# Cross-attention and feed-forward on one core: three value tiles per group, another order of the last group and of the opening, large weights loaded in halves

## The chip, the core and the metric

The kernel runs on one core of a Trainium2 chip. The metric is the device time of one execution in microseconds; less is better. Before the change it is 421.91 us (median of 3 runs, 421.12 to 422.31).

## What is computed

For 16 batches of 100 rows with 512 features, and 361 context rows per batch, cut to what matters:

```python
x = x + xattn(layernorm(x), ctx, mask)
x = x + ffn(layernorm(x))

def xattn(h, m, mask):             # 16 heads of 32
    h = rmsnorm(h) * norm_w
    q, k, v = h @ wq.T, m @ wk.T, m @ wv.T
    a = softmax(where(mask, q k^T * 32**-0.5, -inf)); a = nan_to_num(a)
    return sigmoid(h @ wg.T) * ((a v) @ wo.T)

def ffn(x):
    thought = layer_norm(x)[:, -1, :] @ agg_w + agg_b     # last row of each batch
    for _ in range(4):
        t = gelu(layer_norm(thought) @ d1_w + d1_b)       # 512 to 2048
        thought = thought + (t @ d2_w + d2_b)             # 2048 to 512
    return layer_norm(x + sigmoid(x @ gate_w + gate_b) * (thought @ bc_w + bc_b))
```

The mask marks the padding at a batch's end as allowed, so only keys of the last quarter (TAIL = 90 of 361) can count. The kernel looks at the head of the mask at run time and takes the tail path when nothing in it is set, as with these inputs; another path (full_part) handles the rest and does not run here.

## The kernel before

Matmuls are in fp32, most of them as three products of a rounded high part and a low rest (weights high with data high, high with low, low with high). ScalarE makes the high part of everything, DVE or GpSimd the low part by a subtraction.

The 16 batches go in four groups of four: each_group (L304) runs the body for group 0, twice in a hardware loop, and for the last group. A group computes, on TensorE: turn_x (L461, transposes of the four normalised row blocks), project_q, project_g, project_k and project_v (L475 to L499, all through project, L442, which writes one of the banks ps_mm in turn), per batch batch_scores (L553), turn_half (L578, transposes of half of the probabilities) and mix_batch (L592), then project_o and turn_back (L607), which stand in the next group's body. Values have one tile per batch: 90 context columns as the stationary operand, 512 columns of wv moving, 4 x 3 matmuls. ScalarE copies a tile out (keep_v, L974), exponentiates (raise_half), copies turned probabilities (keep_half); DVE subtracts the maxima (shift_half, L1372), sums and inverts (invert_half, L1386), normalises rows (normalise, L1279, and normalise2, L1429, for the second half of the network); GpSimd divides the probabilities (divide_half, L1789), makes low parts (split_ctx_low L1757, split_low L1765) and takes roots (rstd_of, rstd1_of, thought_rstd), each by a power.

Every engine's program is written out by hand in its order; semaphores tie them. Two places matter. In group 0 the high parts of wo are made ahead of the next group's key copies (L1085), and GpSimd's low parts of wo follow its last division. In the last group the second half of the network begins: turn_x2(0, b) between the projections, gate(0, m) (the feed-forward gate of group 0's rows, 12 matmuls each), then project_o and turn_back of the last group (L726 to L743). Behind it come gate(1, 0..2), turn_thought(0), the agg product, gate(1, 3) and four think steps (L866 to L883), whose idle time on TensorE is filled with the gates of groups 2 and 3 (gate_products, L792).

SP issues all DMAs in order. After the context of the last group: fg; then, when group 3's g and gate 0 are done, d1 (4 MB into w_arena, over the wq and wg parts and x2a); two bias rows; when all rows of x are updated, their last rows into the stage, agg, d2 (4 MB into kv_arena) and bc (L405 to L418):

```python
            sp.wait_ge(done["g"], KD * NG)
            sp.wait_ge(done["fg"], KD)
            load_w("d1", d1)
            ...
            sp.wait_ge(x1_ready, B)
            sp.dma_start(last_row, x[L - 1:L, :, :]).then_inc(last_row_loaded, 16)
```

## Time and profile before

| | us |
|---|---|
| median of 3 runs | 421.91 |
| profiled execution, its own time | 422.25 |
| its span, first to last instruction | 420.4 |
| TensorE busy | 369.8 (88%) |
| DVE busy | 268.4 (64%) |
| ScalarE busy | 170.6 (41%) |
| GpSimd busy | 112.4 (27%) |
| mean granted clock | 0.941 |

The span has these parts: opening to 37.4 us, group 0 to 97, groups 1 and 2 to 161.7 and 226.5, the last group to 290, the opening of the thought to 312.3, four thought steps to 374, the output stage to 420.4. A busy share is an average over all of them. The chain of waits is read backwards from the last instruction; a time in brackets behind an instruction is how long its engine was idle ahead of it, with what ended that.

### The profile page before, as it was taken

The page shows a single profiled execution, that of the slowest core. Times are in us where ns is not written, and L with a number is a line of the kernel's source. Part 1 is how long each engine was busy: PE and PEld are TensorE (multiplying, and loading weights), DVE is VectorE, ACT ScalarE, POOL GpSimd, SP SyncE. Part 2 cuts the span into 40 slices and gives each one's busy share as a digit, 9 for nine tenths or more (in the row PEclk, how much of TensorE's full clock was granted, in tenths as well). Part 3 has the DMA queues.
Part 4 walks back from the last instruction along what each step waited for, and adds up shares of the span by engine and source line. Part 5 has one row for each costly group of instructions (what it writes and reads, how often), then busy time and mean ns, then how long its engine had stood idle before and what let it go on. Part 6 is the DMA issues. An engine that isn't in the chain of part 4 may idle for free.

```text
span 420.4 us, 7962 instructions
## 1 busy us (share of the span) xinstructions
PE 369.8 (88%) x3026; PEld 283.9 (68%) x3026; DVE 268.4 (64%) x519; ACT 170.6 (41%) x364; POOL 112.4 (27%) x112
## 2 busy tenths in 40 slices
PE   1979999999999999999999998799879999975451
PEld 0667867699779789779789877699835455453230
DVE  1475999706998255999253999922665265137996
ACT  1264646432544432354331355541122212129892
POOL 1101445311443020434020343710010000006874
PEclk9989999999999999999999999999999999995555
DMA  6964004000010000002000002007790000100333
GB/s 223 321 153 103 0 12 162 1 2 2 2 39 32 2 2 0 0 0 70 0 0 0 2 2 101 0 2 298 271 418 24 2 0 2 41 0 19 100 87 108
DMA packets 6562, 27.36 MB, mean 65 GB/s; under 512 B 1158, under 2 KB 1286, under 8 KB 5246
## 3 DMA queue, kind: packets, MB, share of 16 engines
q1 hardware_dynamic: 6526, 26.90, 18.7%
q8 instruction: 21, 0.34, 0.3%
q14 instruction: 15, 0.12, 0.1%
HBM read 23.58 MB, written 3.28 MB: 64 GB/s over the span
## 4 chain that ended last, share of the span: by engine, by line
PE 63%; DVE 23%; ACT 6%; issue 6%; ACTq 0%; POOL 0%; DMA 0%; DVEq 0%; POOLq 0%
PE ps_mm L456 39%; PE ps_heads L852 3%; PE ps_heads L828 3%; PE ps_heads L588 3%; DVE probs_t L1391 3%; PE ps_mm L800 3%; DVE probs_t L1381 3%; ACT c_arena L1226 3%; DVE kv_arena L1383 2%; ACT kv_arena L1235 2%; PE ps_pv L602 2%; DVE normed L1285 2%; PE ps_heads L574 2%; DVE normed L1436 1%; DVE probs_t L1396 1%
## 5 line engine op out<-in xcount | busy, mean ns | idle before, releaser
L1794 POOL TENSOR_TENSOR kv_arena<-kv_arena,probs_t 100x720 f32<-100x720 f32 x32 | 45.2, 1414 | 89.9 <-DVE probs_t L1396 88.7
L1010 ACT ACTIVATE kv_arena<-kv_arena 100x720 f32<-100x720 f32 x32 | 25.6, 801 | 64.3 <-DVE kv_arena L1383 64.3
L456 PE MATMUL ps_mm<-c_arena,wkv_arena 128*128 128x360 f32 x128 | 42.3, 472 | 0.0
L1762 POOL TENSOR_TENSOR ctx_l<-c_arena,ctx_h 128x360 fp32r<-128x360 f32 x16 | 14.2, 895 | 75.4 <-ACT ctx_h L988 75.4
L456 PEld LDWEIGHTS ps_mm<-c_arena,wkv_arena 128*128 128x128 f32 x128 | 23.5, 192 | 11.5 <-issue 0.9
L951 ACT ACTIVATE t_arena<-ps_mm,half_gate_b 128x400 f32<-128x400 f32 x16 | 9.5, 593 | 52.3 <-PE ps_mm L456 29.7
L1381 DVE TENSOR_REDUCE probs_t<-ps_heads 100x8 f32<-100x720 f32 x32 | 28.8, 902 | 2.9 <-PE ps_heads L574 2.7
L1019 ACT ACTIVATE kv_arena<-ps_heads 90x800 f32<-90x800 f32 x32 | 26.6, 833 | 8.9 <-PE ps_heads L588 8.8
L1404 DVE SCALAR_TENSOR_TENSOR t_arena<-t_arena,ps_mm 128x400 f32<-128x400 f32 x16 | 9.1, 569 | 32.3 <-PE ps_mm L456 32.3
L1383 DVE TENSOR_TENSOR kv_arena<-ps_heads,probs_t 100x720 f32<-100x720 f32 x32 | 29.0, 907 | 1.1
L588 PE MATMUL ps_heads<-ident,kv_arena 100*90 100x100 f32 x256 | 27.7, 251 | 2.1 <-DVE kv_arena L1383 2.1
L588 PEld LDWEIGHTS ps_heads<-ident,kv_arena 100*90 100x90 f32 x256 | 23.8, 124 | 7.8 <-issue 4.5
L1391 DVE TENSOR_REDUCE probs_t<-kv_arena 100x8 f32<-100x720 f32 x32 | 28.6, 893 | 0.0
L1878 POOL TENSOR_TENSOR x<-x,w_arena 100x512 f32<-100x512 f32 (+1 forms) x16 | 20.4, 1273 | 24.8 <-DVE ps_mm L1714 24.6
L456 PE MATMUL ps_mm<-wv_h,ctx_h 128*90 128x512 f32 x64 | 26.1, 408 | 0.0
L456 PE MATMUL ps_mm<-wv_h,ctx_l 128*90 128x512 f32 x64 | 25.6, 401 | 0.0
L456 PE MATMUL ps_mm<-x_h,wq_h 128*128 128x400 f32 x64 | 22.9, 358 | 3.0 <-DVE x_l L1293 2.8
L456 PE MATMUL ps_mm<-wv_l,ctx_h 128*90 128x512 f32 x64 | 25.1, 392 | 0.0
L1293 DVE TENSOR_TENSOR x_l<-ps_tr,x_h 128x400 fp32r<-128x400 f32 x13 | 7.5, 573 | 26.0 <-ACT x_h L938 26.0
L456 PE MATMUL ps_mm<-x_h,wg_h 128*128 128x400 f32 x64 | 23.5, 368 | 0.0
L456 PE MATMUL ps_mm<-x_l,wq_h 128*128 128x400 f32 x64 | 22.7, 354 | 0.0
L456 PE MATMUL ps_mm<-x_h,wq_l 128*128 128x400 f32 x64 | 22.6, 353 | 0.0
(192 smaller groups left out, 892.9 us busy)
## 6 DMA issues: line engine op xcount, KB each, us to landing
w_arena<-in_d SPq DMA_DIRECT2D x1, 4096.0 KB, 13.3
kv_arena<-in_d SPq DMA_DIRECT2D x1, 4096.0 KB, 15.0
out<-kv_arena SPq DMA_DIRECT2D x16, 200.0 KB
c_arena<-in_ctx_tail SPq DMA_DIRECT2D x4, 720.0 KB, 6.0
x<-in_x SPq DMA_DIRECT2D x1, 2400.0 KB
wkv_arena<-in_wk SPq DMA_DIRECT2D x1, 1024.0 KB, 5.3
a_arena<-in_wq SPq DMA_DIRECT2D x1, 1024.0 KB, 10.5
stage<-in_wv SPq DMA_DIRECT2D x1, 1024.0 KB, 10.3
```

Of the source, the lines that this page charges most:

```text
L456: mm = pe.matmul(bank[0:rows, 0:cols], lhs, rhs, start=(n == 0), stop=(n == len(mats) - 1))
L588: t = pe.transpose(ps_heads[0:TAIL, 2 * k + j, m * L:(m + 1) * L], tail_probs[:, b % 2, k, col:col + TAIL], ident[0:L, 0:L])
L800: mm = pe.matmul(ps_mm[m % 2][:, 0:GL], lhs, rhs, start=(j == 0), stop=(j == parts_of_gate - 1))
L828: mm = pe.matmul(ps_s[32 * j:32 * j + 32, 0, :], th_t[:, k, :], d1[:, k, j * D:(j + 1) * D], start=(k == 0), stop=(k == KD - 1))
L1010: act.activation(w, w, ACT.Exp, scale=SCALE).then_inc(raised, 1)
L1019: act.activation(tail_turned[:, 2 * k:2 * k + 2, :, :].rearrange("p j m n -> p j (m n)"), ps_heads[0:TAIL, 2 * k:2 * k + 2, 0:GL], ACT.Cop ...
L1381: dve.tensor_reduce(mx, heads, AX_X, ALU.max).then_inc(maxed, 1)
L1383: dve.tensor_tensor(tail_probs[:, b % 2, k, :].rearrange("p (j m n) -> p j m n", j=2, m=KD), heads, mx.unsqueeze(3).to_broadcast([L, 2, KD ...
L1391: dve.tensor_reduce(sm, tail_probs[:, b % 2, k, :].rearrange("p (h n) -> p h n", h=8), AX_X, ALU.add).then_inc(summed, 1)
L1762: pool.tensor_tensor(ctx_l[c % 2][:, :, 0:rows], raw, ctx_h[c % 2][:, :, 0:rows].bitcast(F32), ALU.subtract).then_inc(ctx_low_made, 1)
L1794: pool.tensor_tensor(w, w, inv, ALU.mult).then_inc(divided, 1)
L1878: pool.tensor_tensor(row, row, beta_row[:, :], ALU.add).then_inc(x_biased, 1)
```

## The change

- Values of four batches come in three tiles of up to 128 context columns: tile 0 has batch 0 and the last 26 keys of batch 1, tile 1 the first 64 keys of batches 1 and 2, tile 2 the last 26 of batches 2 and 3 and the first 64 of batch 3 (ctx_pieces, with a few columns unused). A tile's copy becomes two or three (7 per group for 4), the split of the context 6 pieces for 4.
- In groups 1 to 3 the place of the fourth value tile is taken by the first gate projection; in group 0 key projections of group 1 move between the last rows' softmax steps, and the wo split behind them (ScalarE: after keep_k(n, 3)).
- Opening: 6 warming matmuls for 8, two key tiles ahead of the first rows, a variance and root for each row, wq's split in two pairs.
- Last group: project_o ahead of most of gate 0, turn_x2(1, b) between its tiles; the DVE's and ScalarE's orders follow, normalise2(0, 0) and (0, 1) stand behind shift_half(g, 3, ...), the others behind both invert_half.
- normalise2 becomes a scalar_tensor_tensor with the root as a broadcast second input.
- d1 and d2 are loaded in halves, agg when the last project_o is done.
- Of statistics1 of the last group, batch 1 moves into think(0), batches 2 and 3 into think(1); their root follows thought_rstd(2).

```diff
+EARLY = 64
+LATE = TAIL - EARLY
...
-HEAT = 8
+HEAT = 6
...
-        self.v_tiles = len(self.chunks) if full else GB
+        self.v_tiles = 3
...
+        def ctx_pieces(geo, c, split):
+
+            if geo.full:
+                first, rows = geo.chunks[c]
+                raw = ctx_t[:, 0:KD * M].rearrange("p (k n) -> p k n", k=KD)
+                return [(split[:, :, 0:rows], raw[:, :, first:first + rows])]
+            raw = ctx_t[:, 0:KD * TKEYS].rearrange("p (k n) -> p k n", k=KD)
+            if c == 0:
+                return [(split[:, :, 0:96], raw[:, :, 0:96]), (split[:, :, 96:P], raw[:, :, TAIL + EARLY:TAIL + 96])]
+            if c == 1:
+                return [(split[:, :, :].rearrange("p k (b n) -> p k b n", b=2),
+                         raw[:, :, TAIL:3 * TAIL].rearrange("p k (b n) -> p k b n", b=2)[:, :, :, 0:EARLY])]
+            return [(split[:, :, 0:EARLY].rearrange("p k (b n) -> p k b n", b=2)[:, :, :, LATE:32],
+                     raw[:, :, 0:2 * (32 - LATE)].rearrange("p k (b n) -> p k b n", b=2)),
+                    (split[:, :, 0:EARLY].rearrange("p k (b n) -> p k b n", b=2)[:, :, :, 0:LATE],
+                     raw[:, :, 2 * TAIL:4 * TAIL].rearrange("p k (b n) -> p k b n", b=2)[:, :, :, EARLY:TAIL]),
+                    (split[:, :, EARLY:P], raw[:, :, 3 * TAIL:3 * TAIL + EARLY])]
+
+        VALUE_ROWS = [[(0, 0, 0, TAIL), (96, 1, EARLY, LATE)],
+                      [(0, 1, 0, EARLY), (64, 2, 0, EARLY)],
+                      [(0, 2, EARLY, LATE), (32, 3, EARLY, LATE), (64, 3, 0, EARLY)]]
+        VALUE_COPIES = 7
+        COPIED = [2, 4, 7]
+        COMPLETE = [1, 3, 5, 7]
...
+                sp.wait_ge(done["g"], KD * NG)
+                load_part("d1", d1, 2, 4)
+                sp.wait_ge(mix_kept, full.group_units * NG if geo.full else B)
+                load_part("d2", d2, 0, FS // 2)
+
             branch(sp, lambda: attend(tail), lambda: attend(full))
 
-            sp.wait_ge(done["g"], KD * NG)
-            sp.wait_ge(done["fg"], KD)
-            load_w("d1", d1)
             sp.wait_ge(low_made["fg"], KD)
             sp.wait_ge(hid_zeroed, 3)
             for dst, name in ((thought, "agg_b"), (d2_rows, "d2_b")):
                 sp.dma_start(dst, a[name].to_broadcast([B, D])).then_inc(bias_row_loaded, 16)
 
+            sp.wait_ge(done["o"], KD * NG)
+            load_w("agg", agg)
             sp.wait_ge(x1_ready, B)
             sp.dma_start(last_row, x[L - 1:L, :, :]).then_inc(last_row_loaded, 16)
 
-            load_w("agg", agg)
-            load_w("d2", d2)
+            sp.wait_ge(done["fg"], KD)
+            load_part("d1", d1, 0, 2)
+            load_part("d2", d2, FS // 2, FS)
             load_w("bc", bc)
...
                 for _ in range(HEAT):
                     pe.matmul(ps_s[:, 0, :], heat[:, 0:P], heat[:, :], start=True, stop=True)
-                for m in range(3):
-                    project_k(tail, 0, m)
+                project_k(tail, 0, 0, bank=0)
+                project_k(tail, 0, 1, bank=1)
                 turn_x(0, 0, open_bank[0])
                 turn_x(0, 1, open_bank[1])
-                project_k(tail, 0, 3)
+                project_k(tail, 0, 2, bank=0)
                 turn_x(0, 2, open_bank[2])
                 turn_x(0, 3, open_bank[3])
+                project_k(tail, 0, 3, bank=1)
                 for m in range(KD):
-                    project_q(0, m)
+                    project_q(0, m, m % 2)
...
+                        project_v(tail, g, 2, bank=0)
+                        turn_half(g, 1, 0)
+                        project_g(g, 2, 0, 8, bank=1)
+                        turn_half(g, 1, 1)
+                        project_g(g, 2, 8, bank=1)
+                        mix_batch(g, 1)
+                        batch_scores(g, 3)
+                        project_g(g, 3, bank=0)
+                        turn_half(g, 2, 0)
+                        project_k(tail, n, 0, bank=1)
+                        turn_half(g, 2, 1)
+                        project_k(tail, n, 1, 0, 2, bank=0)
+                        mix_batch(g, 2)
+                        project_k(tail, n, 1, 2, bank=0)
+                        turn_x(n, 0, ps_tr)
+                        turn_half(g, 3, 0)
+                        project_k(tail, n, 2, 0, 2, bank=1)
+                        turn_x(n, 1, ps_tr)
+                        project_k(tail, n, 2, 2, bank=1)
+                        turn_half(g, 3, 1)
+                        turn_x(n, 2, ps_tr)
+                        project_k(tail, n, 3, 0, 2, bank=1)
+                        mix_batch(g, 3)
+                        turn_x(n, 3, ps_tr)
+                        project_k(tail, n, 3, 2, bank=1)
+                        for m in range(KD):
+                            project_q(n, m, m % 2)
...
+                    pe.wait_ge(x1_ready, GB * g)
+                    turn_x2(0, 0)
+                    project_g(g, 3, 0, 4, bank=0)
+                    mix_batch(g, 2)
+                    turn_x2(0, 1)
+                    project_g(g, 3, 4, 9, bank=0)
+                    turn_x2(0, 2)
+                    turn_half(g, 3, 0)
+                    turn_half(g, 3, 1)
+                    project_g(g, 3, 9, bank=0)
+                    turn_x2(0, 3)
+                    mix_batch(g, 3)
+                    gate(0, 0, 0, 6)
+                    turn_x2(1, 0)
+                    gate(0, 0, 6)
+                    pe.wait_ge(mix_kept, GB * g + GB)
+                    for m in range(KD):
+                        project_o(g, m, (m + 1) % 2)
+                        if m < GB - 1:
+                            turn_x2(1, m + 1)
+                    gate(0, 1, 0, 4)
+                    for b, bank in enumerate((ps_pv, ps_pt[:, 0, :], ps_pt[:, 1, :], ps_s[:, 0, :])):
+                        turn_back(g, b, bank)
+                    gate(0, 1, 4)
+                    gate(0, 2)
+                    gate(0, 3)
...
-            for m in range(KD - 1):
-                gate(1, m)
+            gate(1, 0)
+            gate(1, 1)
             turn_thought(0)
+            gate(1, 2, 0, 4)
             pe.wait_ge(w_loaded["agg"], 16)
             pe.wait_ge(row_loaded, 16 * 2)
             pe.wait_ge(bias_row_loaded, 32)
...
             for k in range(KD):
                 mm = pe.matmul(ps_s[32 * k:32 * k + 32, 1, :], th_t[:, k, :], agg[:, k, :], start=True, stop=True)
             mm.then_inc(down_done, 1)
+            gate(1, 2, 4, 9)
             add_parts(0)
-            gate(1, KD - 1)
-            pe.wait_ge(w_loaded["d1"], 16)
+            gate(1, 2, 9)
+            gate(1, 3)
+            pe.wait_ge(w_loaded["d1"], 32)
...
+                for first, b, key, rows in VALUE_ROWS[c]:
+                    act.activation(tail_values[key:key + rows, b, :], bank[first:first + rows, :], ACT.Copy
+                                   ).then_inc(kept["v"], 1)
...
+                    split_high("fg", 0, tail.v_tiles * NG)
+                    keep_g(g, 2, ps_mm[1])
+                    keep_half(g, 2, 1)
+                    keep_x2(0, 0)
+                    split_high("fg", 1)
+                    keep_batch(g, 2)
+                    keep_x2(0, 1)
+                    split_high("fg", 2)
+                    keep_x2(0, 2)
                     keep_half(g, 3, 0)
-                    keep_x_high(n, 0, ps_tr)
-                    keep_k(tail, n, 1, ps_mm[1])
                     keep_half(g, 3, 1)
-                    keep_x_high(n, 1, ps_tr)
-                    keep_k(tail, n, 2, ps_mm[0])
-                    keep_x_high(n, 2, ps_tr)
+                    split_high("fg", 3)
+                    keep_g(g, 3, ps_mm[0])
+                    keep_x2(0, 3)
                     keep_batch(g, 3)
...
+            def measure_first(b):
+                statistics(0, b)
+                dve.wait_ge(mv_made, b + 1)
+                dve.tensor_scalar(vr[:, b:b + 1], mv[:, b, 1:2], 1.0 + EPS_IN, EPS_LN * EPS_IN, ALU.mult,
+                                  ALU.add).then_inc(first_var_ready, 1)
+
             def normalise(g, b):
                 if b >= 2:
                     dve.wait_ge(xt_done, GB * g + b - 1)
-                if b == 0:
-                    dve.wait_ge(rstd_ready, g + 1)
+                if is_first(g):
+                    dve.wait_ge(first_rstd_ready, b + 1)
+                elif b == 0:
+                    dve.wait_ge(rstd_ready, g)
                 i = GB * g + b
...
                     keep_batch_low(g, 1)
+                    if not is_first(g) and not last:
+                        statistics(n, 3)
+                        variance(n)
+                    if last:
+                        normalise2(0, 0)
+                        normalise2(0, 1)
+                    invert_half(g, 3, 0)
+                    invert_half(g, 3, 1)
                     if last:
                         keep_x2_low(0, 0)
                         normalise2(0, 2)
-                    invert_half(g, 3, 0)
-                    if last:
+                        keep_batch_low(g, 2)
                         keep_x2_low(0, 1)
                         normalise2(0, 3)
-                    invert_half(g, 3, 1)
-                    if last:
                         keep_x2_low(0, 2)
                         normalise2(1, 0)
-                        keep_batch_low(g, 2)
                         keep_x2_low(0, 3)
                         normalise2(1, 1)
+                        keep_batch_low(g, 3)
                         keep_x2_low(1, 0)
                         normalise2(1, 2)
+                        gate_output(g, 0, ps_mm[1])
                         keep_x2_low(1, 1)
                         normalise2(1, 3)
-                        keep_batch_low(g, 3)
+                        gate_output(g, 1, ps_mm[0])
+                        statistics1(g - 1, 2)
                         keep_x2_low(1, 2)
+                        gate_output(g, 2, ps_mm[1])
+                        statistics1(g - 1, 3)
                         keep_x2_low(1, 3)
-                        for m in range(KD):
-                            gate_output(g, m)
-                        for b, bank in enumerate((ps_tr, ps_pt[:, 0, :], ps_pt[:, 1, :], ps_s[:, 0, :])):
+                        gate_output(g, 3, ps_mm[0])
...
-                dve.tensor_scalar(normed[:, b % 2, :], x[:, bass.ds(i, 1), :].rearrange("p a n -> p (a n)"),
-                                  mean1[:, bass.ds(i, 1)], rstd1[:, bass.ds(i, 1)],
-                                  ALU.subtract, ALU.mult).then_inc(norm2_ready, 1)
+                dve.scalar_tensor_tensor(out=normed[:, b % 2, :], in0=x[:, bass.ds(i, 1), :].rearrange("p a n -> p (a n)"),
+                                         scalar=mean1[:, bass.ds(i, 1)], in1=rstd1[:, bass.ds(i, 1)].to_broadcast([L, D]),
+                                         op0=ALU.subtract, op1=ALU.mult).then_inc(norm2_ready, 1)
...
-            for b in range(GB - 1):
-                statistics1(NG - 1, b)
...
-            statistics1(NG - 1, GB - 1)
+            statistics1(NG - 1, 0)
...
+                if s == 0:
+                    statistics1(NG - 1, 1)
+                if s == 1:
+                    statistics1(NG - 1, 2)
+                    statistics1(NG - 1, 3)
...
             def begin():
-                rstd_of(0)
+                for b in range(GB):
+                    pool.wait_ge(first_var_ready, b + 1)
+                    pool.tensor_tensor(rstd[:, b:b + 1], vr[:, b:b + 1], minus_half[:, 0:1], ALU.pow
+                                       ).then_inc(first_rstd_ready, 1)
...
                         divide_half(g, 3, 0)
+                        divide_half(g, 3, 1)
                         split_low("fg", 2)
                         split_low("fg", 3)
-                        divide_half(g, 3, 1)
...
-                if i == 1:
+                if i == 2:
```

## Rows read from the trace of the kernel before

**Rows 1.** busy time by stretch: its length, then each engine, granted clock, DMA share, GB/s
```profile
26.40:29.50 3.10, 3.10 (x9) 3.07 (x10) 2.64 (x6) 0.28 (x1) 0.00 (x0) 0.50 0.68 150
29.50:36.80 7.30, 7.29 (x40) 6.95 (x39) 1.81 (x3) 4.14 (x8) 1.79 (x2) 1.00 0.67 144
...
37.40:97.00 59.60, 57.15 (x544) 45.81 (x548) 41.80 (x63) 28.10 (x49) 20.84 (x17) 1.00 0.10 36
97.00:161.70 64.70, 64.64 (x596) 53.88 (x596) 43.21 (x80) 25.63 (x44) 16.89 (x14) 1.00 0.04 13
...
226.50:290.00 63.50, 59.79 (x588) 52.65 (x589) 48.05 (x79) 27.06 (x46) 20.40 (x18) 0.97 0.11 40
290.00:312.30 22.30, 18.94 (x112) 15.94 (x110) 13.00 (x32) 3.52 (x5) 2.08 (x3) 1.00 0.86 352
```

**Rows 2.** the chain that ended last, group 1: start, length, what
```profile
105.71 2.93 PE ps_mm L456 x12
```

**Rows 3.** the same chain, opening
```profile
8.78 3.60 PE ps_heads L640 x8
12.37 7.37 PE ps_mm L456 x24
```

**Rows 4.** instructions in order of time, opening: start, length, engine, line, operation
```profile
12.19 0.69 DVE L1267 BATCH_NORM_STATS2 st<-x 100x6 f32<-100x512 f32 x1 [8.97 <-DMA x<-in_x]
...
17.14 1.02 POOL L1775 TENSOR_TENSOR rstd<-vr,minus_half 100x4 f32<-100x4 f32 x1 [14.88 <-DVE vr L1276]
...
20.90 2.56 ACT L929 ACTIVATE wq_h<-a_arena,vecs 128x512 fp32r<-128x512 f32 x4
...
26.39 0.67 PE L456 MATMUL ps_mm<-x_h,wq_h 128*128 128x400 f32 x1 [2.84 <-DVE x_l L1293]
```

**Rows 5.** the same view of DVE, GpSimd and TensorE, end of group 0
```profile
70.57 6.99 DVE L1285 TENSOR_SCALAR normed<-x,mv,rstd 100x512 f32<-100x512 f32 x2
...
72.32 4.96 POOL L1769 TENSOR_TENSOR wo_l<-stage,wo_h 128x512 fp32r<-128x512 f32 x4
...
78.58 0.56 PE L471 MATMUL ps_tr<-ident,normed 100*128 100x100 f32 x4 [1.04 <-DVE x_l L1293]
```

**Rows 6.** the same view of DVE and GpSimd, first half of group 0
```profile
42.12 0.74 DVE L1301 SCALAR_TENSOR_TENSOR wg_l<-o_arena,vecs,wg_h 128x512 fp32r<-128x512 f32 x1
...
52.09 1.19 DVE L1396 SCALAR_TENSOR_TENSOR probs_t<-probs_t 100x8 f32<-100x8 f32 x1
...
51.08 1.39 POOL L1794 TENSOR_TENSOR kv_arena<-kv_arena,probs_t 100x720 f32<-100x720 f32 x1
52.43 0.82 POOL L1762 TENSOR_TENSOR ctx_l<-c_arena,ctx_h 128x360 fp32r<-128x360 f32 x1
```

**Rows 7.** the same view of DVE, GpSimd and TensorE, last group
```profile
264.59 3.85 DVE L1436 TENSOR_SCALAR normed<-x,mean,rstd 100x512 f32<-100x512 f32 x1
...
265.62 2.54 POOL L1769 TENSOR_TENSOR fg_l<-stage,fg_h 128x512 fp32r<-128x512 f32 x2
...
270.23 0.56 PE L627 MATMUL ps_tr<-ident,normed 100*128 100x100 f32 x4 [2.21 <-DVE x2a_l L1444]
```

**Rows 8.** the same view of TensorE and DVE, opening of the thought and steps 0 and 1
```profile
305.22 1.07 PE L877 MATMUL ps_heads<-o_arena,c_arena 128*32 128x512 f32 x8 [0.92 <-DVE c_arena L1640]
...
311.34 0.39 PE L808 MATMUL ps_heads<-ident,stage 16*128 16x16 f32 x4 [0.83 <-issue]
...
326.78 0.38 PE L808 MATMUL ps_heads<-ident,stage 16*128 16x16 f32 x4 [0.16 <-DVE stage L1614]
...
342.45 0.42 PE L808 MATMUL ps_heads<-ident,stage 16*128 16x16 f32 x4
...
341.26 0.80 DVE L1614 TENSOR_SCALAR stage<-ps_pv,th_mv,th_rstd 16x512 f32<-16x512 f32 x1 [0.66 <-POOL th_rstd L1865]
```

**Rows 9.** the same view of ScalarE, a value copy of group 1
```profile
109.75 0.58 ACT L978 ACTIVATE kv_arena<-ps_mm 90x512 f32<-90x512 f32 x1
```

**Rows 10.** DMA issues of the whole span: size, us to landing
```profile
w_arena<-in_d SPq DMA_DIRECT2D x1, 4096.0 KB, 13.3
```

399 lines of the change are left out of this document (195 added, 204 removed).

## The prediction

> **What bounds the kernel now.** I read the views in this order. First the stretches by stage [rows 1]: in the two middle groups TensorE is busy for the whole stretch (64.64 of 64.70 us), so any matmul time that goes there is time gained, as long as nothing else becomes late. In group 0 it is busy for 57.15 of 59.60 us (2.45 idle), in the last group for 59.79 of 63.50 (3.71 idle), and from there to the first thought step for 18.94 of 22.30 (3.36 idle). The first 3.1 us of the query projection ran at a granted clock of 0.50, the lower level (1.2 GHz), behind an idle TensorE. Then the chain that ended last, for the price of a value tile and of the opening [rows 2, 3], and the engines' order of time for each wait that the edits move [rows 4 to 9]. Behind 374 us nothing is edited; that part stays at its own length.
>
> **Three value tiles for four.** One tile is 12 matmuls of 512 columns, 2.93 us [rows 2]. A group now has three instead of four, each with 128 context columns as stationary operand and not 90. The moving side (512 columns) is unchanged, so I take the same pace; 2.9 us of TensorE work leave each of the four groups. The cost lies on ScalarE and GpSimd: 7 value copies for 4, and 6 high and 6 low pieces for 4. A copy takes 0.58 us [rows 9] whatever its partitions, so ScalarE gets some 2 us more per group. Its queue is in order: behind the extra copies stand the exponentials and the turned probabilities, for which TensorE waits before mix_batch. ScalarE is busy for 25.63 of 64.70 us [rows 1], so most is hidden; bounds are 0 and the full 2 us per group, and I take 0.3 us as late, since only two of the pieces stand right ahead of such a copy.
> Middle groups: 2 x (2.9 - 0.3) = **-5.2 us**. If the cover is gone it is 2 x 0.9.
>
> **Opening.** Eight warming matmuls took 3.60 us [rows 3]; two fewer give 0.9. A key tile takes 7.37 / 3 = 2.46 us. The first root comes 4.9 us after the first statistics begin (from 12.19 to 17.14 [rows 4]) because it waits for all four rows; now each row has its own root on GpSimd (1.02 us each, possibly less for one column) beside the DVE's statistics of the next row. So: warming ends at 8.78 + 6 x 0.45 = 11.5, two key tiles to 16.4, by when row 0 can be normalised (12.19 + 0.69 + 0.5 + 1.0 + 0.8 = 15.2). Turns, the third and fourth key tile and the turns of rows 2 and 3 end at about 23; the query weights, whose split begins at 20.90, are now split in two pairs around these rows, and their last part is the later one, at about 23.5. The query projection began at 26.39 after 2.84 us of waiting [rows 4], so it begins 2.9 us sooner. With half a microsecond of idle time I expect no lower clock: 9 matmuls took 3.10 us at 0.50 and the next 40 took 7.29 us at 1.00 [rows 1], so 0.34 against 0.18 us each, 1.5 us in all. Together **-4.4 us**; the least is the 0.9 of the warming alone, if a load or the split holds the queries.
>
> **Group 0.** Here the two normalisations of the next group's rows took 6.99 us, until GpSimd was through its four wo_l splits (72.32 + 4.96), and TensorE then waited 1.04 us [rows 5]. The wo split now follows the last key tile, so the normalisations wait only for the divisions of 1.39 us each [rows 6]. Key tiles of the next group are interleaved with the last two rows' softmax, which covers the other waits. Against it: ScalarE's next context split waits for low_made of wo, about 5 us of GpSimd, and the copy of query tile 1 stands behind it; query tile 3 needs that bank, about 0.75 us late by my count. Sum: 2.9 + 2.45 - 0.75 = **-4.6 us** (from -2.9, no wait gone, to -5.4). The context load of group 1 starts after value tile 3 instead of 4 and its first use also moves forward; the margin of about a microsecond is counted as kept.
>
> **Last group to the first thought step.** Before: 3.71 + 3.36 = 7.1 us idle [rows 1]. The normalisation at 264.59 took 3.85 us while GpSimd divided and split the gate weights to 268.16, and TensorE stood 2.21 us at 270.23 [rows 7]. After: the DVE asks for normalise2(0, 2) when (by my count from the scores at 254) GpSimd has fg part 1, two divisions and fg part 2 in a row, 1.3 + 2.8 + 1.3 = 5.4 us. TensorE needs that row ahead of the last two turn_half, so I expect a hole of 4.1 us. The instruction is now a scalar_tensor_tensor with two SBUF inputs. Its nearest rows say that this form waits too: one of eight columns took 1.19 us, from 52.09 to 53.28, which is the end of the second of two GpSimd operations back to back (51.08 + 1.39, then 52.43 + 0.82) [rows 6]. By size it is dearer as well: 0.74 us for 512 columns [rows 6]. Add 0.75 us for turn_x2(0, 1), 0.95 for the low part of row 3 ahead of the gates and 0.6 in the opening of the thought: 6.4 us idle, of the same clock loss as before.
> The output projection first, gates 0 and 1 behind it: from the last turn_back to turn_thought(0) lie 32 + 24 gate matmuls, about 10 us, over the row's copy to the stage, the statistics and the root. The waits of 0.92 and 0.83 us [rows 8] get gate matmuls in front of them. SP's queue: two statistics of group 2 now stand between the last gate_output, so GpSimd's root, its three clears behind it, the bias rows and the agg weights leave some 2 us later, and agg ahead of the copy of the last rows, which may land 2 us later; all of it lies under those 10 us. The 4 MB of d1 landed in 13.3 us [rows 10]; half of it leaves after gate(0, 3), about 11 us ahead of think(0), and by half the size lands in 7; d2's second half has 5 us more. Sum: 2.9 + 7.1 - 6.4 = **-3.6 us** (0 to -9).
>
> **Thought steps.** Three of the four statistics of the last group move from a stretch that waited for a DMA into the steps; each is about 1.0 us of DVE (0.69 and its aggregate). In step 0 it stands between make_parts and the next statistics, where TensorE waits for the DVE's normalised thought (326.78, idle 0.16 [rows 8]): +1.0. In step 1 there are two, with mean and variance 2.3 us; the DVE was done at 342.06, 0.4 before TensorE asked at 342.45 [rows 8]: +1.9. **+2.9 us** (0 to 3.3).
>
> **Sum.** -4.4 - 5.2 - 4.6 - 3.6 + 2.9 = -14.9 us. The profiled execution took 422.25 us (span 420.4 and 1.85 around it), so 407.35; the median of the runs is 0.34 lower, so I predict **407.0 us**.
>
> **Rivals.**
> B, the DVE gets in between two GpSimd operations. Then the hole of 4.1 us shrinks to some 0.2 and the half-rate stretch behind it (1.5 us) goes: 5.4 us less, **401.6 us**. Against it stands 52.09 and the 6.99 us at 70.57 [rows 5, 6], which went through four splits without a gap; for it, that the order of the two engines may fall otherwise, with the DVE first. The Trainium skill (SBUF — State Buffer, "Who interferes with whom") has the shared port pair held "for the whole instruction" by whoever issues first, the other being blocked until that one is done; by that rule a release falls between any two GpSimd instructions and this rival is the result. The same page holds that a DVE instruction with two SBUF inputs contends with a GpSimd instruction that reads SBUF, which speaks against the new form of the normalisation.
> C, the softmax chain takes the place of the removed tile in groups 0 to 2. DVE is busy 43.21 of 64.70 us there [rows 1], and between two rows' scores it has little slack; with ScalarE's copies it could hold TensorE. 3 x 2.9 us come back: **415.7 us**.
> D, the opening is held by a load or the split of wq: only 0.9 of 4.4, **410.5 us**.
> E, the tile doesn't get cheaper: 128 stationary columns make each of three as dear as four thirds of one before; the 11.6 us go, **418.6 us**. Against it, the query matmuls have 128 by 128 weights and take 0.18 us for 400 columns, the pace of the value tile's 0.244 for 512 [rows 1, 2].
> F, slower. The hole before the gates lets the clock fall and it stays at the lower level. A matmul at 0.50 costs 0.16 us more [rows 1]; behind the hole stand 144 gate and output matmuls. All of them: 23 us less the 1.5 counted, **428.5 us**. It decides from (14.9 + 1.5) / 0.16 = 102 matmuls on. In the trace the clock was back after nine.
>
> **How the numbers follow.** Chances: forecast 0.52, B 0.20, D 0.12, C 0.10, E 0.03, F 0.03. The range from 400 to 414 us holds the forecast, B and D and the bounds of most terms, and leaves out C, E and F (0.16) and a few hundredths of the ends. A measurement tells 0.3% (1.3 us) from no change. Faster by more than that are all but F: 0.95, with 0.02 for several worst ends at once giving no change, and 0.03 slower.
>
> **What the profile would show.** Three value tiles of 2.9 us per group and middle groups of about 62.1 us; the query projection starting near 23.5 at full clock; group 0 near 55 us; one normalisation of 3 to 5 us in the last group beside GpSimd; the thought steps 0 and 1 longer by 1 and 2 us with TensorE waiting for the DVE's stage; d1 and d2 landed before they are asked for. Wrong would be: value matmuls slower than 0.24 us each, a DMA as releaser of a key tile or of the up projection, or TensorE idle in the middle groups by more than a microsecond.

## The result, and the profile after

The changed kernel takes 409.63 us (median of 4, 408.61 to 410.13), the kernel before beside it 421.65 us: ratio 0.971 (0.969 to 0.974). The forecast was 407.0 with a range of 400 to 414 and 0.95 on faster. The profiled execution took 409.76 us, its span is 407.9.

First the busy times by stretch, the answer to [rows 1], cut where the stages begin in the kernel after: query projection, group 0, groups 1 and 2, last group to its last row's attention, and from there to the first up projection.

```profile
23.20:33.03 9.83, 8.99 (x49) 8.71 (x50) 5.53 (x10) 7.11 (x15) 2.59 (x3) 1.00 0.66 157
33.03:90.12 57.09, 54.31 (x529) 44.64 (x529) 35.99 (x63) 29.80 (x54) 21.39 (x19) 1.00 0.15 46
90.12:152.95 62.83, 62.11 (x581) 53.27 (x580) 43.66 (x80) 27.70 (x49) 17.34 (x16) 1.00 0.04 13
152.95:215.76 62.81, 62.10 (x581) 53.27 (x580) 43.66 (x80) 27.69 (x49) 17.33 (x16) 1.00 0.04 12
215.76:262.30 46.54, 43.00 (x500) 38.02 (x500) 41.09 (x66) 24.86 (x42) 18.52 (x15) 1.00 0.14 46
262.30:294.35 32.05, 31.97 (x190) 28.56 (x188) 16.29 (x37) 7.08 (x13) 3.17 (x6) 1.00 0.70 281
```

The first two figures of a line are its bounds, then its length and TensorE's busy time. The query projection runs at a clock of 1.00 from the start (0.50 before). The middle groups lost 1.9 us each and now have 0.7 us of idle TensorE where [rows 1] had 0.06. Behind the last row's attention TensorE has next to no idle time up to the thought (0.08 of 32.05 us).

By the starts of the same matmuls in both traces (first score matmul of each group, first up projection of each step; us):

| stage | before | after | difference | forecast |
|---|---|---|---|---|
| to the first scores | 37.48 | 33.03 | -4.45 | -4.4 |
| group 0 | 59.42 | 57.09 | -2.33 | -4.6 |
| groups 1 and 2 | 129.51 | 125.64 | -3.87 | -5.2 |
| last group to up projection 0 | 85.90 | 78.59 | -7.31 | -3.6 |
| four thought steps | 62.10 | 67.61 | +5.51 | +2.9 |
| output | 45.99 | 45.94 | -0.05 | 0 |
| profiled execution | 422.25 | 409.76 | -12.5 | -14.9 |

The total is 2.4 us off, but single terms are off by 2.3, 1.3, 3.7 and 2.6 us, partly against each other. The term of the opening is nearly met in these two executions; experiments 10 to 12 show how much such an opening varies. The waits name the places. TensorE's waits of the profile after, over the whole span: what waited, for whom, us in total, times, longest.

```profile
PE ps_heads L866 <- DVE stage L1716: 4.1, 2, 3.1
PE ps_pv L635 <- ACT kv_arena L1085: 3.8, 7, 1.1
...
PE ps_tr L660 <- DVE x2a_l L1543: 1.3, 2, 0.7
...
PE ps_mm L487 <- DVE x2a_l L1543: 1.0, 1, 1.0
PE ps_mm L487 <- ACT kv_arena L1032: 0.8, 1, 0.8
```

L635 is mix_batch, which waits seven times for ScalarE's copies of turned probabilities (L1085); L866 is the turn of the normalised thought. Neither stood there at this size before (the turn of the thought waited at most 0.83 us [rows 8]). The 2.2 us of [rows 7] have shrunk to two of at most 0.7 us.

In order of time, group 1 after, ScalarE and then TensorE (start, length, engine, line, operation):

```profile
112.90 1.82 ACT L1042 ACTIVATE kv_arena<-ps_mm 26x512 f32<-26x512 f32 x3
114.74 0.83 ACT L1085 ACTIVATE kv_arena<-ps_heads 90x800 f32<-90x800 f32 x1
115.48 0.79 ACT L1076 ACTIVATE kv_arena<-kv_arena 100x720 f32<-100x720 f32 x1
116.17 0.82 ACT L1085 ACTIVATE kv_arena<-ps_heads 90x800 f32<-90x800 f32 x1
...
117.14 0.89 PE L635 MATMUL ps_pv<-kv_arena 90*32 90x100 f32 x32 [0.50 <-ACT kv_arena L1085]
```

The three copies of the third value tile stand ahead of two copies and an exponential, and TensorE's mix starts right behind the last of them. In the last group, DVE and then GpSimd, the answer to [rows 7]:

```profile
252.93 1.28 DVE L1535 SCALAR_TENSOR_TENSOR normed<-x,mean,rstd 100x512 f32<-100x512 f32 x1
...
255.10 2.25 DVE L1535 SCALAR_TENSOR_TENSOR normed<-x,mean,rstd 100x512 f32<-100x512 f32 x1
...
252.37 1.30 POOL L1875 TENSOR_TENSOR fg_l<-stage,fg_h 128x512 fp32r<-128x512 f32 x1 [1.20 <-ACT fg_h L994]
253.63 3.18 POOL L1900 TENSOR_TENSOR kv_arena<-kv_arena,probs_t 100x720 f32<-100x720 f32 x2
256.77 1.72 POOL L1875 TENSOR_TENSOR fg_l<-stage,fg_h 128x512 fp32r<-128x512 f32 x1
```

I had expected the normalisation at 252.93 to wait through four GpSimd operations; it was done in 1.28 us, half a microsecond behind the end of the first. And in thought step 1, DVE, GpSimd, TensorE:

```profile
322.99 1.19 DVE L1760 TENSOR_SCALAR t_arena<-t_arena 128x400 f32<-128x400 f32 x4
325.10 0.75 DVE L1535 SCALAR_TENSOR_TENSOR normed<-x,mean,rstd 100x512 f32<-100x512 f32 x1 [0.91 <-POOL rstd L1885]
...
323.17 1.90 POOL L1885 TENSOR_TENSOR rstd<-vr,minus_half 100x4 f32<-100x4 f32 x1 [14.43 <-DVE vr L1525]
...
328.53 0.39 PE L866 MATMUL ps_heads<-ident,stage 16*128 16x16 f32 x4 [3.06 <-DVE stage L1716]
329.65 4.96 PE L886 MATMUL ps_heads<-w_arena,c_arena 128*32 128x512 f32 x32
```

The moved statistics end in a root on GpSimd, which takes 1.90 us beside four DVE operations and 1.01 us elsewhere; DVE then waits 0.91 us for it ahead of the thought's own statistics. TensorE stands 3.06 us, and the 32 matmuls of the next up projection take 4.96 us, where they take 3.64 us in the other steps: the clock falls behind the wait (granted 0.72 on average from 328.5 to 334.6 us, so in part at the lower level of 1.2 GHz). DVE's four operations take 1.19 us in the same step of the kernel before as well, without a root beside them, so only GpSimd was held up here.

### The profile page after: what moved, and what is told of

The parts are those of the page before. It is cut to its first block, busy times and chain, and to the rows that moved or that the text cites. A ratio compares the mean times of both kernels' runs of the same rounds, so it can differ in the third digit from the quotient of the medians.

```text
span 407.9 us, 7908 instructions
## 1 busy us (share of the span) xinstructions
PE 357.1 (88%) x2975; PEld 277.9 (68%) x2976; DVE 264.9 (65%) x522; ACT 179.2 (44%) x384; POOL 117.0 (29%) x123
## 4 chain that ended last, share of the span: by engine, by line
PE 56%; DVE 18%; ACT 12%; issue 9%; POOL 3%; DVEq 0%; DMA 0%; ACTq 0%; POOLq 0%
PE ps_mm L487 34%; PE ps_heads L886 4%; PE ps_heads L910 4%; PE ps_heads L621 3%; DVE kv_arena L1482 2%; DVE probs_t L1480 2%; DVE probs_t L1490 2%; PE ps_mm L858 2%; ACT kv_arena L1085 2%; ACT c_arena L1317 2%; ACT kv_arena L1042 2%; PE ps_pv L635 2%; ACT kv_arena L1076 2%; DVE kv_arena L1839 2%; PE ps_heads L607 1%
## 5 line engine op out<-in xcount | busy, mean ns | idle before, releaser
L1868 POOL TENSOR_TENSOR ctx_l<-c_arena,ctx_h 128x384 fp32r<-128x384 f32 (+5 forms) x24 | 16.0, 694 | 56.4 <-ACT ctx_h L1053 56.4
L1085 ACT ACTIVATE kv_arena<-ps_heads 90x800 f32<-90x800 f32 x32 | 26.5, 829 | 3.0 <-PE ps_heads L621 2.9
L487 PE MATMUL ps_mm<-att_h,wo_h 128*128 128x400 f32 x64 | 22.5, 352 | 0.0
L487 PE MATMUL ps_mm<-x_h,wg_l 128*128 128x400 f32 x64 | 22.5, 352 | 0.0
L487 PE MATMUL ps_mm<-x_l,wg_h 128*128 128x400 f32 x64 | 22.1, 346 | 0.0
L487 PE MATMUL ps_mm<-att_l,wo_h 128*128 128x400 f32 x64 | 22.1, 345 | 0.0
```

The costliest lines, as they stand in the source:

```text
L487: mm = pe.matmul(ps_mm[bank][0:rows, 0:cols], lhs, rhs, start=(n == 0), stop=(n == len(mats) - 1))
L1085: act.activation(tail_turned[:, 2 * k:2 * k + 2, :, :].rearrange("p j m n -> p j (m n)"), ps_heads[0:TAIL, 2 * k:2 * k + 2, 0:GL], ACT.Cop ...
L1868: s = pool.tensor_tensor(low, raw, high.bitcast(F32), ALU.subtract)
```

## The experiments

All are the changed kernel with one edit, but for experiment 8. Medians vary by a microsecond or more with the opening: the profiled executions of nine kernels with the same opening begin the query projection between 23.36 and 24.73 us. So beside each time stands the span behind the first score matmul, from the profiled execution: 382.9 us before, 374.9 us after.

### 1. The last group's statistics back where they were

```diff
+            for b in range(GB - 1):
+                statistics1(NG - 1, b)
             dve.wait_ge(last_row_loaded, 16)
...
-                if s == 0:
-                    statistics1(NG - 1, 1)
-                if s == 1:
-                    statistics1(NG - 1, 2)
-                    statistics1(NG - 1, 3)
...
-                if i == 2:
+                if i == 1:
                     rstd1_of(NG - 1)
```

> The changed kernel with the last group's statistics1 back in their old place (batches 0 to 2 ahead of the wait for the last rows, batch 3 behind make_parts(0)) and their root behind thought_rstd(1). Theory T: the whole loss of 5.5 us in the thought steps hangs on the moved statistics (0.9 in step 0, 3.3 in step 1 with GpSimd's root at 323.17 held for 0.9 us by raise_gates, 1.3 in step 2 for the clock). The DVE is idle for 3.79 us ahead of the last rows' landing, which hides three of the four. It expects 404.2 us (-5.4) and up projections 15.4 to 15.8 us apart. Rival: the longer form of normalise2 and the later loads lengthen the steps, the statistics only fill idle time; it expects no more than 1 us of gain (408.6 to 409.6).

Measured: 404.72 us (404.53 to 404.89), behind the first scores 369.6: 5.2 us less than the changed kernel. DVE's three statistics fill time in which it waits for the copy of the last rows anyway; in order of time, DVE, the changed kernel and then this one:

```profile
280.93 0.68 DVE L1708 BATCH_NORM_STATS2 th_st<-stage 16x6 f32<-16x512 f32 x1 [3.79 <-DMA stage<-x]
```

```profile
279.06 0.69 DVE L1518 BATCH_NORM_STATS2 st<-x 100x6 f32<-100x512 f32 x1
...
280.99 0.68 DVE L1708 BATCH_NORM_STATS2 th_st<-stage 16x6 f32<-16x512 f32 x1 [0.90 <-DMA stage<-x]
```

The idle 3.79 us shrinks to 0.90, and these statistics of the last rows begin only 0.06 us later. The up projections now lie 15.7, 15.4 and 15.7 us apart, about as before the change. So the move of the statistics, with their root, costs 5.2 us and brings nothing.

### 2. The normalisation as a tensor_scalar again

```diff
-                dve.scalar_tensor_tensor(out=normed[:, b % 2, :], in0=..., scalar=mean1[:, bass.ds(i, 1)],
-                                         in1=rstd1[:, bass.ds(i, 1)].to_broadcast([L, D]), ...
+                dve.tensor_scalar(normed[:, b % 2, :], ..., mean1[:, bass.ds(i, 1)], rstd1[:, bass.ds(i, 1)],
+                                  ALU.subtract, ALU.mult).then_inc(norm2_ready, 1)
```

> The changed kernel with normalise2 as a tensor_scalar again, all else the same. Theory T (rival B of the prediction, made precise): the scalar_tensor_tensor gets in after the running GpSimd operation, the tensor_scalar waits until GpSimd has nothing queued; normalise2(0, 2), asked for at 252.93, then waits to about 258.5 and TensorE's hole before turn_x2(0, 2) grows by 4 us: 413.5 us, with one L1535 instruction of 4 us or more. Rival: the form makes no difference and the order of the two engines changed; it expects 409 to 410 us, less 0.1 for the shorter instruction.

Measured: 409.93 us (409.75 to 410.13), behind the first scores 374.5, 0.4 us less. The theory fell. The instruction's own view, this kernel and then the changed one (ns: least, median, longest):

```profile
L1535 DVE TENSOR_SCALAR normed<-x,mean,rstd x16: 515/537/1992, 249.4 to 337.9; 100x512 f32<-100x512 f32 x16
```

```profile
L1535 DVE SCALAR_TENSOR_TENSOR normed<-x,mean,rstd x16: 722/743/2255, 248.6 to 337.4; 100x512 f32<-100x512 f32 x16
```

The longest is 2 us in either form: the form is not what let DVE in. It only makes each of 16 normalisations 0.2 us longer.

### 3. The wo split back ahead of the keys

```diff
                         keep_batch(g, 2)
+                        for k in range(KD):
+                            split_high("wo", k)
                         keep_k(tail, n, 1, ps_mm[0])
...
                         keep_k(tail, n, 3, ps_mm[1])
-                        for k in range(KD):
-                            split_high("wo", k)
```

> The changed kernel with ScalarE's wo high parts back behind keep_batch(g, 2) of group 0, ahead of the last two key copies. Theory T: in their new place they hold the query copies (GpSimd's wo_l of 5.07 us is on the chain and TensorE waits 0.56 us at 85.54) and little else; back early, the DVE's normalisations of group 1's rows are held by the splits again for some 5 us and TensorE then waits 2 to 3 us for turn_x: 411 to 412.5 us. Rival: the place of the split costs the group its missing 2 us; it expects 407.5 us.

Measured: 410.02 us (409.56 to 412.01), group 0 56.84 us for 57.09. Neither held. The wait of 0.56 us for the query's bank went, one of 0.39 us for a key transpose came, and DVE's two normalisations beside the four splits took 1.26 and 0.91 us, where [rows 5] has 6.99 us for two. The place of this split is worth 0.25 us in the new order; group 0's missing gain lies elsewhere.

### 4 and 5. ScalarE's copies

Experiment 4 takes the extra copies away:

```diff
-                for first, b, key, rows in VALUE_ROWS[c]:
-                    act.activation(tail_values[key:key + rows, b, :], bank[first:first + rows, :], ACT.Copy
-                                   ).then_inc(kept["v"], 1)
+                act.activation(tail_values[:, c, :], bank[0:TAIL, :], ACT.Copy).then_inc(kept["v"], 1)
```

> The changed kernel with one copy of 90 rows per value tile in place of two, two and three; the second half's rows are therefore not put in their places (batch 3 mixes with batch 2's rows), all instruction sizes of TensorE stay. Theory Q (ScalarE's queue: the three copies of the third tile, 1.8 us together, stand ahead of the turned probabilities of batch 1, for which TensorE waits 0.74 us in the middle groups and 1.14 us in group 0): these waits go, middle groups 62.1 us and group 0 about 56, 406.4 us in all (405.9 to 407.0). Rival V (VectorE's softmax chain is as late and takes their place): 409.3 to 409.9 us.

Measured: 407.62 us (407.17 to 408.46), behind the first scores 371.95, 2.9 us less. Groups 1 and 2 take 62.01 and 61.98 us, group 0 56.45. The view of matmul groups in group 1, the changed kernel and then this one (line, shapes, count, busy, mean, idle ahead of it):

```profile
L635 PE MATMUL ps_pv<-kv_arena 90*32 90x100 f32 x128 | 3.6, 252 | 0.7 <-ACT kv_arena L1085 0.7
```

```profile
L635 PE MATMUL ps_pv<-kv_arena 90*32 90x100 f32 x128 | 3.6, 252 | 0.0
```

(The counts of copies and mix_batch's index follow. The kernel leaves out the placing of the second half's rows, so its result is not the right one; every instruction of TensorE keeps its size.) The median is 0.6 us above what theory Q allowed (its opening was 0.7 us later); the stage times are close to those that it gave. Experiment 5 keeps all copies and only moves them:

```diff
                     raise_half(g, 2, 0)
-                    keep_v(tail, g, 2, ps_mm[0])
                     keep_half(g, 1, 0)
                     raise_half(g, 2, 1)
                     keep_half(g, 1, 1)
+                    keep_v(tail, g, 2, ps_mm[0])
                     keep_g(g, 0, ps_mm[1])
...
                         keep_half(g, 0, 0)
-                        split_ctx_high(tail, g, 2)
                         raise_half(g, 1, 1)
                         keep_half(g, 0, 1)
+                        split_ctx_high(tail, g, 2)
```

> The changed kernel with nothing left out, only ScalarE's order: the copies of the third value tile behind the two copies of batch 1's turned probabilities, and in group 0 the third context split behind batch 0's. Theory Q: the waits of 0.74 us in each middle group and of 1.14 and 0.6 us in group 0 go, 3.2 to 3.8 us in all, 406.0 us (405.5 to 406.8), middle groups 62.1 us. Rival V: 409.3 to 409.9 us. Between them (408) if the bank of the third tile or its low split then holds the next projection.

Measured: 408.08 us (406.97 to 408.20), behind the first scores 372.3, 2.6 us less. In group 0 it gains 1.6 us (55.48). In group 1 only 0.1 (62.73): from scores to scores the stretch with the copies is 0.5 us shorter, the next is 0.4 longer, where TensorE waits 0.23 us for DVE's shifted scores. So both held a part: the queue was late, and with the copies only moved DVE is late right behind it. Experiment 4 did not lose this second part (34.99 us for that stretch, as in the changed kernel), so the copies take part in it; how stays open.

### 6. The fastest version

Experiments 1, 2 and 5 together.

> The order of ScalarE of the run before, together with the last group's statistics put back ahead of the last rows, and the normalisation as a tensor_scalar. If the three are independent: 404.7 less 3.4 less 0.3, 401.0 us (400.3 to 402.0). Rival: what the groups save comes back as a wait for the halves of the large weights, which leave no sooner by the same amount, or for the last rows' copy: 403 to 404.5 us.

Measured: 401.83 us (401.52 to 402.51), ratio to the kernel before 0.954 (0.951 to 0.957), behind the first scores 366.65. From the changed kernel's 374.87 the three alone give 5.2 + 0.4 + 2.6 = 8.2 us, and 8.2 is measured: they are independent, and no load comes late. It is 7.8 us faster than the change as it was made.

### 7. d1 and d2 in one piece each

```diff
-                sp.wait_ge(done["g"], KD * NG)
-                load_part("d1", d1, 2, 4)
-                sp.wait_ge(mix_kept, full.group_units * NG if geo.full else B)
-                load_part("d2", d2, 0, FS // 2)
...
-            load_part("d1", d1, 0, 2)
-            load_part("d2", d2, FS // 2, FS)
+            load_part("d1", d1, 0, 4)
+            load_part("d2", d2, 0, FS)
```

(TensorE's waits for the two weights follow.)

> The changed kernel with d1 and d2 each loaded whole, in the place of their second halves (behind gate(0, 3)). Theory T: 8 MB from 281.8 us on at the rate of before (4 MB in about 10 us of transfer after 3) put d1 at about 294 to 295, where it is asked for (294.35), and d2 at about 305, 5 us behind its first use at 299.75: 414 us, less what fills the gap. Rival: the halves hide nothing that was not hidden, as d1 and d2 were both in time before: 409.6 us.

Measured: 416.50 us (415.44 to 417.00), 6.4 us more behind the first scores, and 2.5 us above the theory. TensorE in order of time:

```profile
295.24 0.39 PE L862 MATMUL ps_heads<-ident,stage 16*128 16x16 f32 x4 [1.32 <-DMA w_arena<-in_d]
...
304.86 5.34 PE L906 MATMUL ps_heads<-kv_arena,c_arena 128*32 128x512 f32 x32 [3.45 <-DMA kv_arena<-in_d]
```

Both weights are late, by 1.32 and 3.45 us, and the down projection behind the longer wait takes 5.34 us for 3.64, at a granted clock of 0.68. The theory had counted the second wait but neither the first nor the clock. The halves carry the new order: with the output projection moved forward, the last gate ends sooner and the old loads would not keep up. The whole of d1 landed in 12.8 us, a half in 8.0 (median).

### 8. The kernel before, its splits later

This is the kernel before, four value tiles and all.

```diff
-                        for k in range(KD):
-                            split_high("wo", k)
...
                     keep_k(tail, n, 3, ps_mm[1])
+                    if is_first(g):
+                        for k in range(KD):
+                            split_high("wo", k)
...
                         divide_half(g, 3, 0)
+                        divide_half(g, 3, 1)
                         split_low("fg", 2)
                         split_low("fg", 3)
-                        divide_half(g, 3, 1)
```

(On ScalarE the high parts of fg 2 and 3 move behind keep_g(g, 3).)

> The kernel before, four value tiles and all, with one thing of the change: the splits on ScalarE and GpSimd that stood beside VectorE's normalisations come later (all four of wo behind the next group's last key tile, the third and fourth of the gate weights behind both divisions of the last batch). Theory H (the normalisations of 6.99 and 3.85 us were held by GpSimd, and TensorE's waits of 1.04 and 2.21 us and the half-clock stretch behind the second are their price): 0.5 to 1.0 us come back in group 0 and 3 to 3.7 in the last group, 417.4 us (416.9 to 418.2). Rival G (the later splits hold the gate projections or the output projection instead): 420 to 421.3 us.

Measured: 426.30 us (423.97 to 427.14), ratio 1.012 (1.008 to 1.016): slower, past even rival G (behind the first scores 386.8 us for 382.9; the rest is its opening). In order of time, DVE (the answers to [rows 5] and [rows 7]) and then TensorE:

```profile
70.75 2.06 DVE L1287 TENSOR_SCALAR normed<-x,mv,rstd 100x512 f32<-100x512 f32 x2
...
268.22 1.35 DVE L1438 TENSOR_SCALAR normed<-x,mean,rstd 100x512 f32<-100x512 f32 x1
...
92.22 0.45 PE L456 MATMUL ps_mm<-x_h,wq_h 128*128 128x400 f32 x1 [2.88 <-ACT t_arena L956]
...
276.50 0.42 PE L456 MATMUL ps_mm<-x2a_h,fg_h 128*128 128x400 f32 x1 [3.03 <-POOL fg_l L1771]
```

6.99 became 2.06 us, 3.85 became 1.35, and TensorE's waits of 1.04 and 2.21 us are gone: this half of theory H is shown. But 2.88 us come back at the query projection, for whose bank ScalarE's copies queue behind the context split and so behind GpSimd's wo, and 3.03 us at the gates. Each wait pulls the clock down. Busy times by stretch, around the first and around it:

```profile
89.00:92.20 3.20, 0.34 (x2) 0.01 (x1) 0.00 (x0) 1.32 (x4) 2.52 (x3) 1.00 0.00 0
92.20:97.00 4.80, 4.78 (x18) 4.76 (x19) 0.00 (x0) 0.86 (x2) 0.99 (x2) 0.64 0.00 0
```

Moving the splits later is no gain by itself. In the changed kernel the same move of wo costs little: the wait at the query's bank is 0.56 us there.

### 9. The hole, made by hand

```diff
+                        dve.wait_ge(low_made["fg"], 3)
                         normalise2(0, 2)
```

> The changed kernel with one wait more: VectorE starts the normalisation of the last group's third row only when GpSimd is through the two divisions and the third split of the gate weights, the delay that the prediction expected and the profile did not show (1.28 us there). Theory: the row is then ready at about 258.4 in place of 254.2, TensorE stands some 3 us more (4.2 less the two later waits of 0.67 and 0.38 us), and up to 1 us of lower clock follows: 412.5 to 413.7 us. Rival: the two turned probabilities and the gate tile behind it cover most: at most 410.7 us.

Measured: 416.48 us (415.70 to 417.81), ratio 0.991 (0.987 to 0.994), behind the first scores 380.0: 5.1 us more. TensorE in order of time:

```profile
260.74 0.93 PE L660 MATMUL ps_tr<-ident,normed 100*128 100x100 f32 x4 [4.82 <-DVE x2a_l L1543]
```

Busy times by stretch, ahead of it and behind it:

```profile
254.00:260.70 6.70, 1.50 (x9) 1.16 (x9) 2.10 (x5) 1.38 (x3) 4.93 (x4) 0.79 0.00 0
260.70:265.50 4.80, 4.76 (x31) 4.60 (x35) 1.87 (x3) 2.47 (x4) 0.00 (x0) 0.58 0.00 0
```

The wait for this row grows from 0.67 to 4.82 us, but a wait of 0.38 us behind it goes. By stages 5.2 us lie between the last group's first scores and up projection 0: TensorE is idle for 7.2 us there, 3.6 more, and busy for 76.6 us in place of 75.0, which is the clock of 0.58. From there to the end it is the changed kernel's time (113.5 us). The time missed the theory's range upwards for two reasons: 5.1 us came where it had 2.9 to 4.1, since the clock cost more than it allowed, and the opening was late (the query projection from 24.73). Nothing covers a late row here, so the hole that the prediction counted would have cost what it said, had it come.

### 10 to 12. The opening

Experiment 10 has eight warming matmuls for six (HEAT = 8), experiment 11 four in the version of experiment 6 (HEAT = 4).

> The changed kernel with eight warming matmuls in place of six. By the prediction's working the warming stands on the path of the opening and two more cost 0.9 us: 410.5 us, query projection from 24.3. Rival: the opening's end is set by the query weights, whose split waits for a small load at 18.7 us: TensorE's waits of 0.36 and some 0.8 us take the warming up and it costs 0 to 0.3 us: 409.5 to 410.0 us.

> The fastest version so far (copies behind, statistics back, tensor_scalar form: 401.8 us) with four warming matmuls in place of six. If the warming is simply on the path: 0.9 us less, 400.9. Rival: the clock rises at the same time whatever came before, so that key matmuls run at the lower level for longer, and the first rows' load and the small load ahead of the query weights set the end: 401.5 to 402.5 us.

Measured: 411.13 us (410.09 to 411.41) for eight; span behind the first scores 374.9, so all of the difference is in the opening. The three kernels with six on the same chip leave 35.2 to 35.8 us of their medians ahead of the first scores, this one 36.2: 0.4 to 1.0 us more. That is nearer to the 0.9 us of the theory than to none, but it doesn't exclude 0.3. For four: 402.80 us (401.83 to 403.65). Beside experiment 9 on the same chip the part ahead of the first scores is the same (36.6 and 36.5 us), so two fewer bring nothing more, and the time lies above both theories, nearer to the rival. In order of time, TensorE, this version and then the changed kernel with its six:

```profile
11.54 7.43 PE L487 MATMUL ps_mm<-c_arena,wkv_arena 128*128 128x360 f32 x16 [0.80 <-DMA c_arena<-in_ctx_tail]
```

```profile
11.07 5.24 PE L487 MATMUL ps_mm<-c_arena,wkv_arena 128*128 128x360 f32 x16
```

The first key matmul now waits 0.80 us for the context's load. But the sixteen key matmuls also take 7.43 us, where they took 5.24 in the changed kernel, 6.65 in experiment 6 and 5.51 to 6.56 in the seven others with six warming matmuls. So the load is one cause, and key matmuls that run slowly for longer, as the rival had it, are another of at least the same size in this execution (0.8 us against experiment 6). Why their pace differs stays open, as the granted clock of the profile reads 1.00 in all of these stretches. This spread is a part of why the openings vary.

Experiment 12 undoes the root per row:

```diff
-                measure_first(0)
-                measure_first(1)
-                normalise(0, 0)
-                measure_first(2)
-                normalise(0, 1)
-                measure_first(3)
+                for b in range(GB):
+                    measure_first(b)
+                normalise(0, 0)
+                normalise(0, 1)
...
-                    pool.wait_ge(first_var_ready, b + 1)
+                    pool.wait_ge(first_var_ready, GB)
```

> The changed kernel with one part of the opening undone: GpSimd takes the four roots of the first rows only after the statistics of all four, and VectorE normalises behind them, as before. Theory (the root per row is what lets the rows' turns follow the second key tile): the first normalised row comes at about 18.0 in place of 14.0 us, TensorE's turns at 18.4 in place of 16.1, the query projection 2 to 2.5 us later, with up to 1.5 us of lower clock: 411.8 to 413.6 us. Rival (the query weights' split behind the small load at 18.7 us sets the end of the opening either way): 409.8 to 410.6 us.

Measured: 412.73 us, but from 411.02 to 416.56 in six executions; the fastest is 2.4 us above the fastest of the changed kernel. The median lies where the theory had it. The profiled execution is the slowest of the six. Less the span behind its first scores (375.6 us) the median leaves 37.1 us, where the nine kernels with a root per row leave 34.8 to 36.5. So that the root per row gains is shown, but not how much: 0.6 to 2.3 us by this measure. TensorE in order of time:

```profile
19.56 0.93 PE L503 MATMUL ps_tr<-ident,normed 100*128 100x100 f32 x4 [3.09 <-DVE normed L1384]
...
20.95 5.01 PE L487 MATMUL ps_mm<-c_arena,wkv_arena 128*128 128x360 f32 x8
```

The turns come at 19.56 us for 16.14, behind a wait of 3.09 us for 0.36, and eight key matmuls then take 5.01 us where they take 2.61 in the changed kernel, at a granted clock of 0.50, the lower level. That the executions spread over 5.5 us would fit a clock that falls behind this wait in some and not in others; only one was profiled, so this is argued.

## Why the prediction was right and where it was wrong

- **Faster, and in the range: right, but the nearness of the sum is luck.** Five of six terms had the right sign and the sixth was nothing. Two of them, group 0 and the thought steps, fell outside their own bounds, and the sum is only 2.4 us off because the errors cancel.
- **Opening, -4.4: met in the profiled pair (-4.45), in part by luck.** The projection started at 23.36 us (23.5 forecast) at full clock, but this is the earliest of nine executions with this opening, and the latest started at 24.73. By medians less the profiled spans the opening gained 4.0 us in the runs of the result and 1.7 to 3.2 us in those of experiments 1 to 7 and 9. The root per row gains, by an amount that isn't sharp (experiment 12), as does the warming (10), whose gain ends at six (11). The sum took every key matmul at one pace, and that varied.
- **Value tile, 2.9 us: right; its late part, 0.3 us, was mis-sized.** In the middle groups 0.7 us of TensorE's time are the wait in ScalarE's queue, behind three copies and not "two of the pieces". Without it the groups take 62.0 us (4), so the tile itself is worth 2.7 us of the 2.9.
- **Group 0, -4.6: -2.33 came, outside its bounds. The step that took all 2.45 us of idle time as gone failed.** The long normalisation and its wait of 1.04 us did go, and the wait for the query's bank came as 0.56 us for 0.75. But idle time is 2.78 us in all, as 0.6 and 1.1 us in ScalarE's queue came in. With the order of experiment 5 the group takes 55.5 us, about the 55 of the forecast.
- **Last group, -3.6: the hole of 4.1 us did not come.** DVE was let in between two GpSimd operations, the mechanism of rival B, which the forecast had taken for the less likely. Its price was right: made by hand it costs 5.1 us (9) where rival B counted 5.4, as 3.6 us of idle time and 1.6 us of low clock. Of the 7.3 us gained 2.9 are the tile, 3.5 the idle time (7.1 to 3.6) and the rest is the clock of [rows 1]. Rival B's total of 401.6 did not come: its last group would have gained 9.0 us and not 7.3, and groups 0 to 2 and the thought steps gave back the rest.
- **The form of the normalisation: wrong.** I argued that it waits like the row at 52.09 and so costs; it made no difference to the waits (2).
- **Thought steps, +2.9: +5.51 came, outside the bounds of 0 to 3.3. Step 0 was right (0.9 for 1.0), step 1 mis-sized** (3.3 for 1.9), as the root's part was counted at nothing: 1.90 us for 1.01 beside DVE, and DVE's wait of 0.91 us for it. Step 2 (+1.3) was not counted at all: it is the clock behind a wait of 3.06 us.
- Rivals C and D did not come as wholes. Of C a smaller part came, 0.7 of 2.9 us in each middle group, and from ScalarE's copies rather than the softmax on DVE. E and F: the tiles kept their pace, and the clock came back after each wait.

The Trainium skill (SBUF — State Buffer, "Who interferes with whom") speaks of an exclusive lock for a whole instruction and of issue order as what decides. Of the traces, those after agree: in all eleven profiled executions with this order of the last group the two normalisations took 1.2 to 1.3 and 2.0 to 2.3 us, each let in behind one or two GpSimd operations. The trace before does not: one normalisation of group 0 lasted 6.5 us. Its own view, the kernel before:

```profile
L1285 DVE TENSOR_SCALAR normed<-x,mv,rstd x3: 530/533/6528, 70.6 to 78.4; 100x512 f32<-100x512 f32 x3
```

It ended 0.3 us behind the last of four wo splits [rows 5], so it passed several boundaries between GpSimd instructions. What decides whether DVE is let in at the first boundary or at the fifth stays open; the instruction's form made no difference in the last group (2), and in experiment 3 beside the same four splits it took 1.26 and 0.91 us.

## What to carry to other kernels

Work that fills an engine's wait for a DMA costs nothing there; moved onto a serial chain it costs its own time, its partner's on the other engine, and the clock behind the wait that it makes (5.2 us here for three statistics and their root). When a dense engine is relieved, list what the change adds to the queues of the others, and put it behind the instruction that the dense engine waits for, not ahead of it. Moving a blocker later is a gain only if its own readers have slack too: the same idea cost the kernel before 1.2%.

## What the runs showed of the hardware

- A TensorE wait of about 3 us or more was followed by matmuls at a lower clock in each of five places: 3.06, then 4.96 us for 3.64; 3.45, then 5.34; 3.09, then 5.01 for 2.61; 2.88, then 0.64 over 4.8 us; 4.82, then 0.58 over 4.8 us. The shorter one of 2.21 us in the kernel before [rows 7] was too: 0.67 over the 4.8 us behind it. The waits in groups 0 to 2 of the changed kernel, 1.1 us at most, left it at 1.00. Worked out from these five places, a long wait costs an estimated 1.3 to 2.4 us more than its length.
- A root on GpSimd of 1.01 us took 1.90 us beside four short tensor_scalars of DVE, which took their 1.19 us as without it. In the other direction DVE's normalisation of 0.54 us took 1.2 to 6.5 us beside GpSimd's operations.
- DVE got in behind one or two GpSimd operations in all eleven profiled executions with the changed order of the last group. The long waits were seen once each, in the one profiled execution of the kernel before: 6.5 us in group 0, and 3.85 us in the last group [rows 7].
- The first sixteen key matmuls took between 5.24 and 6.65 us in nine profiled executions with the same opening, and 7.43 us behind four warming matmuls.
